# Cross attention: the score product in three rounded terms, rounded products of a step side by side, the norm's low parts on GpSimd

### What does this kernel compute?

```python
def cross(x, keys, vals, mod, Wq, bq, Wo, mask):      # twice: layer 0 (no mask), layer 1 (mask)
    xn = layer_norm(x) * scale + shift                # by batch
    q = (xn @ Wq + bq).reshape(8, 512, 16, 32)        # layer 1 has no bq
    s = einsum('bqhd,bkhd->bhqk', q, keys) / sqrt(32) # k = 77 tokens
    a = softmax(where(mask, s, min))
    return x + gate(einsum('bhqk,bkhd->bqhd', a, vals).reshape(8, 512, 512) @ Wo)

x = cross(x, keys0, vals0, ...)
x = x + g_msa * self_attention(x)
x = cross(x, keys1, vals1, ...)
x = x + g_mlp * mlp(x)
```

### What does the change do?

1. The prologue splits each block of keys into a rounded high part and a low part on GpSimd (two operations for each of 16 blocks), and stores and later loads both.
2. ScalarE writes a query block's rounded high part, and VectorE a low part from the same bank (`query_low`). The score product becomes three rounded products, high by high keys, high by low keys and low by high keys. In layer 1 the mask's bf16 product moves ahead of them and reads a smaller mask by broadcast.
3. Within a step, the query and output products come directly behind the score product, ahead of transposes, the product with the values and the norm.
4. The low part of a norm tile (four for each batch) moves from VectorE to GpSimd.
5. To make room, the shifted scores are written into `probs`, and the attention output has one buffer and a spare slot where it had two buffers. This moves some waits.

```diff
@@ prologue
-        keys = sb("keys", [P, 8, 4 * L])
+        keys = sb("keys", [P, 2, 4 * L])
+        keys_high, keys_low = sb("keys_high", [P, 8, 4 * L], F32R), sb("keys_low", [P, 8, 4 * L], F32R)
...
+            def keys_split(i):
+                pool.wait_ge(k_evac, i + 1)
+                if i == 8:
+                    pool.wait_ge(k_out, 16 * 16)
+                pool.tensor_copy(keys_high[:, i % 8, :], keys[:, i % 2, :]).then_inc(k_high, 1)
+                pool.wait_ge(k_high, i + 1)
+                pool.tensor_tensor(keys_low[:, i % 8, :], keys[:, i % 2, :], keys_high[:, i % 8, :].bitcast(F32), ALU.subtract).then_inc(k_low, 1)
...
+            for i in range(8):
+                keys_split(i)
             norm_rstd(pool, k.norm, k.norm_bufs, 0, k.neg_half)
+            for i in range(8, 16):
+                keys_split(i)
@@ schedule of a cross phase
                     score(b, n, par)
+                    if after and n % 2 == 0 and 2 <= n <= 2 * NG:
+                        query_low(b + 1, n // 2 - 1, 1 - par)
+                    if after and n < 2 * NG:
+                        query(b + 1, n // 2, n % 2)
+                    if before and 0 <= u < 2 * TT:
+                        project(b - 1, u // 2, u % 2, 1 - par)
                     if n >= TURN_LAG:
                         turn(b, n - TURN_LAG)
                     elif before:
                         turn(b - 1, n - TURN_LAG + STEPS)
-                    if after and n < 2 * NG:
-                        query(b + 1, n // 2, n % 2)
                     if rest == 0 and g >= 0:
                         attend(b, g, par)
...
                     if after2:
                         norm(b + 2, n)
-                    if before and 0 <= u < 2 * TT:
-                        project(b - 1, u // 2, u % 2, 1 - par)
@@ GpSimd
-            def norm(b, n):
+            def norm(b, step):
+                n, ch = b + off, step - NORM_TURN - 2
                 if not is_first(b):
-                    norm_in(b, n, mod)
+                    norm_in(b, step, mod)
+                if 0 <= ch < KC:
+                    pool.wait_ge(nm.high.sem, nm.high.at(n, ch + 1))
+                    pool.tensor_tensor(by_tile(xl[:, ch, :]), in_place(bf, ch), by_tile(xh[:, ch, :].bitcast(F32)), ALU.subtract).then_inc(nm.low.sem, 1)
@@ VectorE
+            def query_low(b, m, par):
+                high = qh[par][:, m, :].bitcast(F32)
+                dve.wait_ge(c.dense_out.sem, c.dense_out.at(b + off, 5 + m))
+                if layer == 0:
+                    dve.scalar_tensor_tensor(ql[par][:, m, :], dense[m % 2][:, :], bq[:, m:m + 1], high, ALU.add, ALU.subtract).then_inc(c.query_low.sem, 1)
+                else:
+                    dve.tensor_tensor(ql[par][:, m, :], dense[m % 2][:, :], high, ALU.subtract).then_inc(c.query_low.sem, 1)
@@ TensorE, score
-                last = pe.matmul(score_ps[n % 2][:, 0:GL], queries[par][:, g, t * P:(t + 1) * P], keys[par][:, g, :],
-                                 start=True, stop=layer == 0)
                 if layer == 1:
-                    last = pe.matmul(score_ps[n % 2][:, 0:GL], ones[:, :], mask_add[:, :, :, :].rearrange("o b h t -> o (b h t)")[:, bass.ds(b * GL, GL)],
-                                     start=False, stop=True)
+                    pe.matmul(heads4(score_ps[n % 2][:, 0:GL]), ones[:, :], mask_add[:, bass.ds(b, 1), :].broadcast_to([P, HG, L]),
+                              start=True, stop=False)
+                high, low = (q[par][:, g, t * P:(t + 1) * P] for q in (qh, ql))
+                kh, kl = (x[:, g, :] for x in keys[par])
+                pe.matmul(score_ps[n % 2][:, 0:GL], high, kh, start=layer == 0, stop=False)
+                pe.matmul(score_ps[n % 2][:, 0:GL], high, kl, start=False, stop=False)
+                last = pe.matmul(score_ps[n % 2][:, 0:GL], low, kh, start=False, stop=True)
                 last.then_inc(c.scored.sem, 1)
```

More of the change, by code:

```diff
@@ L163, in prologue @@
         k_mm, k_evac, v_mm, v_evac, gates_out = (sem(x) for x in ("k_mm", "k_evac", "v_mm", "v_evac", "gates_out"))
-        k_out, v_out = sem("k_out"), sem("v_out")
+        k_out, v_out, k_high, k_low = (sem(x) for x in ("k_out", "v_out", "k_high", "k_low"))
         blocks = []
@@ L186, in store_keys @@
                 layer, m, half = 1 - i // 8, i % 8 // 2, i % 2
-                sp.wait_ge(k_evac, i + 1)
-                sp.dma_start(k.keys[layer][4 * half:4 * half + 4, m].rearrange("b p t -> p b t"),
-                             keys[:, i % 8, :].rearrange("p (b t) -> p b t", b=4)).then_inc(k_out, 16)
+                sp.wait_ge(k_low, i + 1)
+                for to, part in ((k.keys, keys_high), (k.keys_low, keys_low)):
+                    sp.dma_start(to[layer][4 * half:4 * half + 4, m].rearrange("b p t -> p b t"),
+                                 part[:, i % 8, :].bitcast(F32).rearrange("p (b t) -> p b t", b=4)).then_inc(k_out, 16)
             def store_vals(i):
@@ L231, in _ @@
             sp.wait_ge(gates_out, 48)
[L232 removed]
+            sp.wait_ge(k_out, 16 * 32)
             sp.wait_ge(v_out, 16 * 2 * len(vtiles))
@@ L614, in count @@
             return Count(nc, ctx, f"x_{name}", per, unit)
-        self.keys_in = count("keys_in", HG, 16)
+        self.keys_in = count("keys_in", 2 * HG, 16)
+        self.query_low = count("query_low", NG)
         self.vals_in = count("vals_in", 1, 16)
@@ L661, in cross_phase @@
         xh, xl, gate, gated, res = k.xh, k.xl, k.gate, k.gated, k.res
-        queries = [sb(f"queries{n}", [P, NG, S]) for n in range(2)]
-        keys = [sb(f"keys{n}", [P, NG, GL]) for n in range(2)]
+        qh, ql = [sb(f"qh{n}", [P, NG, S], F32R) for n in range(2)], [sb(f"ql{n}", [P, NG, S], F32R) for n in range(2)]
+        keys = [[sb(f"keys{n}{x}", [P, NG, GL], F32R) for x in ("h", "l")] for n in range(2)]
         vals = sb("vals", [L, D])
-        scores = sb("scores", [P, 4, GL])
         mx, sums, inv = sb("mx", [P, 2, HG]), sb("sums", [P, STEPS, HG]), sb("inv", [P, STEPS, HG])
@@ L669, in cross_phase @@
         probs_t = [sb(f"probs_t{n}", [L, HG, S]) for n in range(2)]
-        ah, al = [sb(f"ah{n}", [P, NG, S], F32R) for n in range(2)], [sb(f"al{n}", [P, NG, S], F32R) for n in range(2)]
+        ah, al = sb("ah", [P, NG + 1, S], F32R), sb("al", [P, NG + 1, S], F32R)
         bq = sb("bq", [P, KC])
         if layer == 1:
-            mask_u8, mask_add, ones = sb("mask_u8", [1, B * L], U8), sb("mask_add", [P, B, HG, L], BF16), sb("ones", [P, P], BF16)
+            mask_u8, mask_add, ones = sb("mask_u8", [1, B * L], U8), sb("mask_add", [P, B, L], BF16), sb("ones", [P, P], BF16)
         dense, score_ps, turn_ps = [ps(f"dense{n}") for n in range(2)], [ps(f"score{n}") for n in range(2)], [ps(f"turn{n}") for n in range(2)]
@@ L691, in per_head, with att_slot, schedule @@
             return ap.unsqueeze(2).broadcast_to([P, HG, L])
+        def att_slot(g, par):
+            return NG if g == 0 and par else g
         block = k.block
-        def schedule(eng, weights, score, turn, query, query_out, attend, attend_out, norm_in, norm, project, project_out, next_weights):
+        def schedule(eng, weights, score, turn, query, query_out, query_low, attend, attend_out, norm_in, norm, project, project_out, next_weights):
             def entry(b, par, before, after, after2):
@@ L707, in entry @@
                         query_out(b + 1, n // 2 - 1, 1 - par)
-                    if rest == 1 and g >= 0:
+                    if rest == 1 and g >= 0 and g != 1:
                         attend_out(b, g, par)
-                    elif rest == 1 and before:
+                    elif rest == 1 and g < 0 and before:
                         attend_out(b - 1, g + NG, 1 - par)
                     score(b, n, par)
+                    if after and n % 2 == 0 and 2 <= n <= 2 * NG:
[4 more added lines that the diff above has]
+                        project(b - 1, u // 2, u % 2, 1 - par)
                     if n >= TURN_LAG:
@@ L722, in entry @@
                         attend(b - 1, g + NG, 1 - par)
+                    if rest == 1 and g == 1:
+                        attend_out(b, g, par)
                     if after2:
                         norm(b + 2, n)
-                    if before and 0 <= u < 2 * TT:
-                        project(b - 1, u // 2, u % 2, 1 - par)
                     if isinstance(b, int) and b >= B - 2 and n in NEXT_AT[b - B + 2]:
@@ L737, in schedule @@
                 query_out(0, m, 0)
+                query_low(0, m, 0)
             for n in range(STEPS):
@@ L777, in load_keys @@
                     rows = slice(HD * r, HD * r + HD)
-                    sp.dma_start(keys[par][rows, :, r * L:(r + 1) * L],
-                                 k.keys[layer][bass.ds(b, 1)].rearrange("o g p t -> (o p) g t")[rows]
-                                 ).then_inc(c.keys_in.sem, 16)
+                    for to, part in zip(keys[par], (k.keys, k.keys_low)):
```

(35 more changed lines are left out.)

36 lines of the change are left out of this document (17 added, 19 removed).

### Where does the old version spend its time?

One profiled execution on the slowest core, in us unless ns is written; L12 is line 12 of the kernel. 1 busy time (PEld: TensorE's weight loads), 2 busy tenths in 40 slices (PEclk: granted clock), 3 DMA queues, 4 the chain that ended last, 5 costly groups with the idle time before them and its releaser, 6 DMA issues. The chain is left out here.

```text
span 2653.0 us, 45332 instructions
## 1 busy us (share of the span) xinstructions
PE 2468.6 (93%) x13712; PEld 1838.1 (69%) x13712; DVE 1588.8 (60%) x4096; ACT 1247.1 (47%) x2692; POOL 1003.9 (38%) x1234
## 2 busy tenths in 40 slices
PE   7789999868999999999998789999899999999997
PEld 4357677556776767667675467776678888888886
DVE  3168788656667666667676377778544434443442
ACT  1155555328787777878777355455331111111110
POOL 0024444346666566666665324444301101110111
PEclk9889999889999999999999899999999999999998
DMA  9511122233233332423333011313231101100110
GB/s 276 153 66 58 62 93 79 94 99 102 68 89 81 92 100 60 113 66 93 80 105 112 22 59 65 102 63 107 85 118 52 52 0 51 51 29 22 51 36 16
DMA packets 129476, 207.42 MB, mean 78 GB/s; under 512 B 39903, under 2 KB 40672, under 8 KB 129264
## 3 DMA queue, kind: packets, MB, share of 16 engines
q1 hardware_dynamic: 119023, 171.36, 22.0%
q0 software_dynamic: 10240, 33.56, 3.4%
HBM read 115.87 MB, written 38.65 MB: 58 GB/s over the span
## 5 line engine op out<-in xcount | busy, mean ns | idle before, releaser
L1467 DVE CUSTOM_DVE_ANT_0 s_scores<-s_ps_score,s_mask_add 128x512 f32<-128x512 f32 x512 | 333.4, 685 | 257.2 <-PE s_ps_score L1547 247.1
L1342 POOL TENSOR_SCALAR s_probs<-s_probs,s_inv 128x512 f32<-128x512 f32 x512 | 350.0, 697 | 266.5 <-DVE s_inv L1474 265.6
L1383 ACT ACTIVATE s_probs<-s_scores,s_low_score 128x512 f32<-128x512 f32 x512 | 366.8, 721 | 88.8 <-DVE s_low_score L1467 68.3
L1392 ACT COPY s_probs_t<-s_ps_turn 128x512 f32<-128x512 f32 x512 | 272.3, 583 | 129.6 <-PE s_ps_turn L1557 129.5
L1726 ACT ACTIVATE m_hid<-m_ps_hid,m_b 128x512 f32<-128x512 f32 x128 | 88.3, 690 | 508.8 <-PE m_ps_hid L104 472.4
L859 POOL TENSOR_TENSOR x_probs<-x_probs,x_inv 128x308 f32<-128x308 f32 x256 | 198.4, 778 | 330.8 <-DVE x_inv L972 329.1
L1557 PEld LDWEIGHTS s_ps_turn<-ident,s_probs 128*128 128x128 f32 x2048 | 232.8, 142 | 109.7 <-POOL s_probs L1342 51.4
L1557 PE MATMUL s_ps_turn<-ident,s_probs 128*128 128x128 f32 x2048 | 273.2, 277 | 29.2 <-ACT s_probs_t L1392 23.4
L1755 DVE CAST m_hh<-m_hid 128x512 fp32r<-128x512 f32 x128 | 57.0, 445 | 358.5 <-ACT m_hid L1726 358.5
L910 ACT ACTIVATE x_probs<-x_scores 128x308 f32<-128x308 f32 x256 | 118.0, 461 | 326.9 <-DVE x_scores L982 326.6
L104 PE MATMUL m_ps_hid<-k_xh,k_w 128*128 128x512 f32 x768 | 250.8, 392 | 2.7 <-ACT m_hid L1726 1.5
(11 more groups left out here) (163 smaller groups left out, 5125.1 us busy)
## 6 DMA issues: line engine op xcount, KB each, us to landing
s_stack<-s_high_part SPq DMA_DIRECT2D x512, 64.0 KB, 2.0
x_after_cross<-k_res POOLq DMA_DIRECT2D x64, 256.0 KB, 2.4
norm_x<-x_after_cross SPq DMA_DIRECT2D x16, 1024.0 KB, 7.9
s_stack<-s_with_cos SPq DMA_DIRECT2D x256, 64.0 KB, 2.0
k_res<-x_after_cross SPq DMA_DIRECT2D x16, 1024.0 KB, 6.1
p_w<-L_xcond_adaLN_W SPq DMA_DIRECT2D x9, 1024.0 KB, 14.2
norm_x<-x SPq DMA_DIRECT2D x8, 1024.0 KB, 5.3
k_res<-x SPq DMA_DIRECT2D x8, 1024.0 KB, 5.3
```

The costliest lines, as they stand in the source:

```text
L1342: pool.tensor_scalar(tile, tile, inv[:, n % PR:n % PR + 1], 0.0, ALU.mult, ALU.add).then_inc(probs_done.sem, 1)
L1383: act.activation(probs[:, n % PR, :], scores[:, n % 2, :], ACT.Exp, bias=low_score[:, n % PR:n % PR + 1], scale=-1.0, accum_out=sums[:, n ...
L1392: act.copy(probs_t[:, r, 2 * i:2 * i + 2, :], turn_ps[i][:, :].rearrange("p (c n) -> p c n", c=2)).then_inc(turned_out.sem, 1)
L1467: dve.tensor_tensor_reduce(scores[:, n % 2, :], score_ps[n % 2][:, :], mask_add[:, 2 * half + n % 2, :], 1.0, BIG, ALU.add, ALU.min, low_s ...
```

### How fast was the old version?

| | |
|---|---|
| median of 3 runs | 2654.33 us (2652.72 to 2658.65) |
| profiled execution, its own time | 2654.66 us |
| span of the profile | 2653.0 us |
| granted TensorE clock, mean | 0.973 |
| TensorE busy | 2468.6 us, 93% |
| VectorE busy | 1588.8 us, 60% |
| ScalarE busy | 1247.1 us, 47% |
| GpSimd busy | 1003.9 us, 38% |
| score products (float32, two matmuls each) | 512 matmuls, 183.9 us, mean 441 ns |
| addition of a 128x512 tile on GpSimd in the cross phases | 1305 ns |
| low part of a 128x512 norm tile on VectorE | 661 ns |

### What happened to the run time?

Run time went up by 1.4%.

The changed kernel took 2691.02 us (median of 4 runs, 2688.18 to 2694.86), beside 2653.52 us of the kernel before in the same job. The ratio is 1.0139, with a 95% interval of 1.0119 to 1.0158: 37 us slower, where 2637 us and a gain of 17 us had been forecast.

The account below looks back on a forecast made before the run. TensorE was taken to bound both cross phases. From 2654.3 us, 22 us saved by shorter scores and 5 us added for prologue, key loads and zeroing gave 2637 us, range 2614 to 2662.

Parts of the forecast that it names:

- TensorE bounds the cross phases, so a shorter score shortens every one of the 256 steps: Both cross phases: TensorE busy 99.97 of 100 us in layer 1, 69.7 of 70 in layer 0, so shorter scores save time.
- Three short rounded products take 0.435 us, 0.085 us less than the float32 pair: Score product of each step: three rounded products at 0.145 us each replace two float32 passes of 0.52 us together.
- paced by weight loads at 0.19 us: Rival, score product: three take 0.57 us, 13 us lost plus 5 in prologue, 2672 us; slower by over 0.2%: chance 0.15.
- The new order is worth nothing, put at zero: Within a step: still one change from float32 to rounded products and back, now also in step 15; saving put at zero.
- 22 us saved over 256 steps: Cross phases: a saving of 0.085 us in each of 256 steps, 22 us in all.
- The prologue, the key loads and the zeroing cost 5 us together: Prologue's 32 new operations, second set of key loads and larger zeroing at phase starts: perhaps 5 us together.
- VectorE stays level, since it gives four operations and takes four: VectorE, each batch: gives up four low parts of the norm, takes four of the queries, so its load stays level.
- GpSimd has room for the norm's low parts, with rare waits: GpSimd: four more operations a batch at 1.3 us, 5 us of some 46; result needed two steps later, only rare waits.
- Full granted clock: TensorE in both cross phases: taken to run at full granted clock where the change acts.

### Why was the prediction wrong?

The main cause of the 37 us is work put in front of TensorE where it does not flow: at the end of the prologue and at the start of the two cross phases. The prologue's end came 17.2 us later in the profiled execution, and the two first score products another 7.9 and 9.1 us later. The prediction priced all of this at 5 us, and this is the step that failed above all. The gain in full flow, on which the forecast of 2637 us rested, was less than half of what was forecast.

- **TensorE bounds the cross phases, so a shorter score shortens every one of the 256 steps.** Right in the full flow of layer 1, where it was busy 99.97 of 100 us before and 99.84 after. In layer 0 it idles 1.6 of 70 us after the change, so not all saved work became time; the 79% that the prediction gave for VectorE is layer 1's, in layer 0 it was busy 57.98 of 70 us, 83%. And the step fails outside the full flow: from batch 6 on TensorE was busy for 5.3 us less in the two phases together, and they took 7.0 us longer.
- **Three short rounded products take 0.435 us, 0.085 us less than the float32 pair.** Right as a size only behind another rounded product: 0.43 us. The products are not paced by weight loads at 0.19 us; they follow each other by 0.14 us.
- **The new order is worth nothing, put at zero.** This step failed. In layer 0 nearly every score of the new order stands behind float32 transposes, where the first rounded product takes 0.23 us instead of 0.14, so the three take 0.51 us against 0.52 before. The query and output products get part of that back, since they now stand behind rounded ones, but new waits of the output product, for the bank that it is written to, take it. In layer 1 the mask's product ahead of the score makes the first one take 0.25 us in either order; mask and score together took 0.56 us against 0.65 before. With the order of before put back alone the kernel took 2684.55 us, ratio 1.0107 instead of 1.0139: the order cost 5 to 8 us.
- **22 us saved over 256 steps.** A batch in full flow (batch 4) gained nothing in layer 0 (44.6 to 44.7 us) and 1.3 us in layer 1 (46.4 to 45.1 us), which would be 10 us over eight batches of layer 1. The forecast had 1.4 us for each of the 16.
- **The prologue, the key loads and the zeroing cost 5 us together.** This is the term that was most mis-sized. The 16 more stores, of 154 KB in rows of 308 bytes, take about 1.8 us each and stand ahead of the last weight loads. Without them, and with all the new operations on GpSimd kept, the prologue ended at 118.8 us instead of 136.4 (130.7 to 132.4 in three other profiles with the stores), and the kernel took 2676.35 us, ratio 1.0071. The term counted GpSimd's operations, which cost nothing there, and never looked at the queue. Moved to ScalarE's queue, the stores let the prologue end at 126.0 us and the kernel take 2683.18 us: roughly half of their cost is their place on the queue, the rest stays.
- **VectorE stays level, since it gives four operations and takes four.** Right as a sum (1588.8 us before, 1584.9 after), and wrong as a reason. The operations taken stand at another place of its program: in front of the norm of batch 1, which it used to make while TensorE worked on the queries. TensorE idled 8.1 and 8.0 us there. With that norm moved forward alone, the wait in layer 1 fell to 3.2 us and the kernel to 2680.92 us, ratio 1.0096.
- **GpSimd has room for the norm's low parts, with rare waits.** Right in full flow. With them back on VectorE the kernel took 2687.31 us, ratio 1.0114, and its batches in full flow were 0.8 to 1.0 us longer.
- **Full granted clock.** The prediction read it from windows in full flow and used it for the whole. At layer 1's start and in its first batch the granted clock was 0.77 instead of 0.86 and 0.88 instead of 1.00, and TensorE was busy for 4.3 us more there. What lowered it is not shown: with the idle at this start cut from 8.0 to 3.2 us the clock was 0.74 and 0.90.

With stores left out, the old order and the norm moved, the kernel took 2665.65 us, 12 us over the kernel before. What keeps it there is shown by place and not by a run of its own: the starts are still 10 us and the first batches 8 us longer than before the change. Why the first batches are long stays open. GpSimd's slower low parts are a small part of it: in the changed kernel TensorE's wait for them grew from 2.9 to 3.5 us and from 2.7 to 3.2 us, while its wait for the norm's tiles grew from 2.0 to 3.0 and from 1.2 to 2.8 us. With the low parts back on VectorE the two batches took 43.4 and 42.5 us instead of 45.4 and 44.1, but two kernels that left them on GpSimd (the one without the stores, the one with the stores on ScalarE's queue) took 43.6 and 43.4 us as well. The last two batches of each phase, where the weights of the next phase are split, are also 2 to 5 us longer in the changed kernel; no run took that apart.

### What carries over to other kernels?

A saving per step has to be multiplied by the steps in full flow only, and set against every start: for each operation added, ask what stands behind it in the program of its engine, also before the loop. Extra stores are priced by their row size and by what is queued behind them, here about 1.8 us for 154 KB in rows of 308 bytes, and not by their bytes. When a product changes its kind, look at what stands ahead of it: here, in layer 0, the step from float32 to rounded products costs about 0.1 us wherever it falls, so reordering moves it and does not remove it. And a clock that is read in full flow does not hold for the starts: here the granted clock was 1.00 in full flow, and 0.77 and 0.88 at the start and in the first batch of layer 1.

### What did the runs show of the hardware?

- The first rounded product of 308 columns takes 0.23 us from start to start behind float32 transposes and 0.24 to 0.25 us behind the mask's bf16 product, also where a rounded product stands ahead of the mask; each further one takes 0.14 us. Two weight loads recorded with 0.19 us each follow each other by 0.14 us without a pause.
- Stores in rows of 308 bytes move about 80 to 105 GB/s from one queue and 92 to 118 GB/s from two, where weight loads reach 386 to 412 GB/s.
- Behind an idle of 8.0 us, float32 transposes ran at a granted clock of 0.50, and behind one of 3.2 us rounded products of 512 columns did, 0.43 us apart instead of 0.23. The length of the idle alone does not tell it: in the kernel before, TensorE kept 1.00 in layer 1 behind an idle of 2.7 us, and in layer 0 it ran at 0.56 from 158 to 164 us, behind one of 2.9 us.
- One batch in full flow is 3.4 to 5.2 us longer than its neighbours, at the same place in the profiles of similar programs: batch 3 of layer 0 before the change (48.0 instead of 44.6 us), batch 3 of layer 1 after it (49.8 instead of 45.1 us) and in five of its six edits, none with the low parts on VectorE. In the two shown below, VectorE stands still for about 4 us in which it waited for nothing that the profile shows, and TensorE waits for its result. Timeline of the kernel before (VectorE, then TensorE), then of the one after:

```profile
292.85 0.48 DVE L980 TENSOR_REDUCE x_mx<-x_ps_score 128x4 f32<-128x308 f32 x1 [3.87 <-issue]
...
293.89 0.79 PE L1051 MATMUL x_ps_score<-x_keys,x_queries 128*128 128x308 f32 x2 [2.73 <-DVE x_scores L982]
```

```profile
1702.59 0.48 DVE L1008 TENSOR_REDUCE x_mx<-x_ps_score 128x4 f32<-128x308 f32 x1 [4.07 <-issue]
...
1703.64 0.31 PE L1094 MATMUL x_ps_score<-x_mask_add,x_ones 128*128 x1 [3.11 <-DVE x_probs L1010]
```

It stands just behind the turn of the loop over batches. In both stops the DMA queue of kind instruction moves packets of 8 KB (four within 289 to 295 us, two within 1700 to 1704 us), and in the kernel with the low parts on VectorE none passes at that place; such packets pass without a stop elsewhere, and no run showed the cause. It moves the balance between two kernels by up to 5 us, as much as some of the terms above.
